# A graph layer and a routed feed-forward layer on one core: sums over partitions by column groups, a third turning bank, 106-row transfers in two pieces, and a later wait for reloads

**Trace summary.** The page is one execution under the profiler, slowest core; times in us unless marked ns, Lnnn a source line. Parts: engine busy times, 40 slices in busy tenths (PEclk is TensorE's granted clock), DMA queues, the critical chain, the costliest instruction groups (busy, mean ns, idle before and its releaser), DMA issues.

```text
span 1610.9 us, 36408 instructions
## 1 busy us (share of the span) xinstructions
PE 1167.9 (72%) x7640; PEld 629.2 (39%) x7648; DVE 1078.0 (67%) x2594; ACT 894.4 (56%) x1939; POOL 984.4 (61%) x1254
## 2 busy tenths in 40 slices
PE   4989899999666555655556565676666339999975
PEld 2545444444322222222222222234444226676741
DVE  6776326666677576777878777656657975777626
ACT  3455455555645444444445544437666787788810
POOL 6223177676777777777777777777777006766400
PEclk9999999999979788889978878879999759999975
DMA  6445278877888888888888889888888527777548
GB/s 208 144 146 170 84 229 276 266 232 253 271 277 276 269 253 248 258 290 293 303 294 298 297 270 302 253 242 252 251 248 243 212 87 234 244 234 238 145 168 299
DMA packets 140572, 384.92 MB, mean 239 GB/s; under 512 B 22286, under 2 KB 22416, under 8 KB 140452
## 3 DMA queue, kind: packets, MB, share of 16 engines
q0 software_dynamic: 76416, 250.05, 51.6%
q1 hardware_dynamic: 63508, 132.49, 22.9%
q10 hardware_dynamic: 528, 1.05, 0.2%
HBM read 323.78 MB, written 59.72 MB: 238 GB/s over the span
## 4 chain that ended last, share of the span: by engine, by line
PE 42%; POOL 22%; issue 16%; DMA 9%; DVE 4%; ACT 3%; POOLq 2%; DVEq 0%; SPq 0%; ACTq 0%
POOL work L642 22%; PE ps L912 14%; PE ps L1013 12%; DMA work<-table,work 7%; PE ps L1106 6%; PE ps L1117 3%; PE ps L1108 3%; POOLq L637 2%; ACT slots L827 1%; ACT wparts L817 1%; DMA work<-in_x 1%; PE ps L958 1%; PE ps L1179 1%; PE ps L1153 1%; DVE slots L1650 1%
## 5 line engine op out<-in xcount | busy, mean ns | idle before, releaser
L642 POOL DMA_INDIRECT work<-table,work x832 | 792.6, 953 | 290.6 <-issue 235.3
L1013 PE MATMUL ps<-work 128*128 x2056 | 560.8, 423 | 329.2 <-DMA work<-table,work 314.2
L1013 PEld LDWEIGHTS ps<-work 128*128 128x128 f16 x2056 | 213.7, 104 | 566.4 <-issue 416.6
L770 ACT ACTIVATE work<-work,ones 128x512 f16<-128x512 f16 x259 | 185.4, 716 | 300.4 <-PE ps L1016 300.0
L764 ACT ACTIVATE work<-iota_row,work 128x128 f16<-128x128 f32 x1040 | 331.3, 390 | 31.6 <-ACT work L770 23.9
L912 PE MATMUL ps<-wparts,slots 128*128 128x512 f16 x1176 | 273.0, 383 | 17.9 <-DVE slots L1300 11.8
L701 POOL DMA_INDIRECT slots<-x_d,betab x114 | 110.0, 965 | 139.5 <-DVE betab L1580 70.9
L912 PEld LDWEIGHTS ps<-wparts,slots 128*128 128x128 f16 x1176 | 112.1, 99 | 140.1 <-DVE slots L1300 14.3
L1382 DVE TENSOR_SCALAR inv<-ps 128x1 f32 (+2 forms) x49 | 7.8, 158 | 233.3 <-PE ps L1016 227.5
L1106 PE MATMUL ps<-work,wparts 128*128 x456 | 155.3, 381 | 0.9 <-ACT wparts L856 0.3
L856 ACT COPY wparts<-ps 128x1024 f16<-128x1024 f16 x114 | 115.2, 1011 | 38.6 <-PE ps L1117 37.4
(11 more groups left out here) (281 smaller groups left out, 1536.5 us busy)
## 6 DMA issues: line engine op xcount, KB each, us to landing
work<-in_x SPq DMA_DIRECT2D x96, 256.0 KB, 2.9
work<-in_w_t SPq DMA_DIRECT2D x48, 512.0 KB, 4.2
work<-table,work POOLq DMA_INDIRECT x832
table<-work SPq DMA_DIRECT2D x48, 256.0 KB, 2.0
x_d<-work SPq DMA_DIRECT2D x48, 256.0 KB
x_d<-slots SPq DMA_DIRECT2D x48, 256.0 KB
slots<-x_d SPq DMA_DIRECT2D x48, 256.0 KB
out_x<-slots SPq DMA_DIRECT2D x48, 256.0 KB
```

The source lines that it names most:

```text
L642: pool.indirect_dma_start(out=gath[:, g % GRING, w, :], out_offset=None, in_=table[:, :], in_offset=bass.IndirectOffsetOnAxis(ap=idx_all[: ...
L770: act.activation(hot[:, slot, :, :], away[:, slot % 2, :, :], ACT.Relu, bias=ones[:, 0:1], scale=-1.0).then_inc(c_hot, 1)
L1013: pe.matmul(ps[:, ds(bank, 1), :], hot[:, s, w, :], gath_row[:, ds(at + (2 * w + half) * D, D)].unsqueeze(1), start=False, stop=True, skip ...
```

**Starting point.**

| what | value |
|---|---|
| time, median of 3 runs | 1616.33 us (1616.28 to 1617.91) |
| profiled execution | 1613.05 us, span 1610.9 us |
| busy in the span | PE 1167.9, DVE 1078.0, ACT 894.4, POOL 984.4 us |
| 20 to 185 us (first stage), PE busy | 153.0 of 165 us |
| 395 to 1200 us (gathers), PE and POOL busy | 496.2 and 609.7 of 805 us |
| 1290 to 1330 us (maps), PE and ACT busy | 14.4 and 33.6 of 40 us |
| 1525 to 1550 us (sums), PE busy, granted clock | 23.0 of 25 us, 0.74 |
| 1570 to 1611 us (mix and output), PE busy, clock, DMA | 21.5 of 41 us, 0.50, 299 GB/s |

**Task.**

```python
x = x + gnn(layernorm(x), src, dst, ...)      # x: 6250 x 512 f32, 106250 edges sorted by dst
x = x + ffn(layernorm(x), gate, w1, w2)       # 16 experts, FF = 256, top 2

# gnn: agg = segment_sum(x[src], dst); neigh = agg / max(degree, 1)
#      h = x @ W_self + b_self + neigh @ W_neigh; layer norm; PReLU; + x
# ffn: top 2 of 16 experts per token
#      h      = silu(x @ w1[e]^T)                      per routed token
#      h_mean = sum over the tokens of e of h / count  (one row of 256 per expert)
#      y_mean = h_mean @ w2[e]^T                       (one row of 512 per expert)
#      out    = softmax(top 2 logits) mixed over y_mean rows
```

**Change tried.** The last tile's 106 rows are stored and reloaded as 96 and 10 rows (its first load from `x` stays whole). The first stage turns into three PSUM banks, two tiles ahead; lists made beside it use fewer banks and are handed over in two halves. ScalarE no longer makes distances and one-hots for steps that do not exist; the positions of the first 32 tiles are summed one step earlier, into bank 6; 22 instead of 16 one-hot matrices stand ahead of the copy of the last turned tile. The 32 products of `sums` with a column of ones become 8 products with a stationary 32-column pattern (one column of ones) in four column groups, followed by a copy and four transposes. The last additions wait for 28 reloaded tiles at first, and for the other 21 at tile 24.

```diff
-LOW_FIRST = 16
+LOW_FIRST = 22
-POS_AT = (5, 0)
+POS_AT = (6, 0)
+EVEN = TAIL - TAIL % 16
+PIECES = ((0, EVEN), (EVEN, TAIL - EVEN))
+def pieces_of(rows):
+    return PIECES if rows == TAIL else ((0, rows),)
+        XBANKS, ZBANK = (0, 1, 7), 2
...
# sync: store_table; load_x1 and store_out in the same way
-                sp.dma_start(table[i * P:i * P + r, :], tb[0:r, i % HALF, :]).then_inc(a_st[i % HALF], 16)
+                for a, n in pieces_of(r):
+                    sp.dma_start(table[i * P + a:i * P + a + n, :], tb[a:a + n, i % HALF, :]).then_inc(a_st[i % HALF], 16)
...
-            sp.wait_ge(c_away, STEPS + 3)
-            sp.wait_ge(c_hot, STEPS + 2)
+            sp.wait_ge(c_away, STEPS)
+            sp.wait_ge(c_hot, STEPS)
...
+                for a, n in pieces_of(rows):
+                    sp.dma_start(slots[a:a + n, ds(i, 1), :], x1_d[ds(i * P + a, n), :].unsqueeze(1)).then_inc(
+                        f_back if i < RAW else f_late, 16)
...
# scalar
+            turned_high(0)
+            normal(2)
             for i in range(TILES):
-                turned_high(i)
-                if i + 2 < TILES:
-                    normal(i + 2)
+                if i + 1 < TILES:
+                    turned_high(i + 1)
+                if i + 3 < TILES:
+                    normal(i + 3)
                 if i:
                     neigh_high(i - 1)
...
-                    act.wait_ge(c_hot, k + 2)
-                    distance(k + 3, (s + 3) % 2)
-                    one_hots(k + 2, (s + 2) % HOTS)
+                    if not late or k + 3 < STEPS:
+                        act.wait_ge(c_hot, k + 2)
+                        distance(k + 3, (s + 3) % 2)
+                    if not late or k + 2 < STEPS:
+                        one_hots(k + 2, (s + 2) % HOTS)
...
# tensor
-                     LIST_AT[2] + 1: lambda: edges_of_steps(2, 4), LIST_AT[3]: ends,
+                     LIST_AT[2] + 2: lambda: edges_of_steps(2, 4), LIST_AT[3]: ends,
...
-                if i >= 2:
-                    pe.wait_ge(a_lo, i - 1)
+                if i >= 3:
+                    pe.wait_ge(a_lo, i - 2)
...
             turn_x(0)
+            turn_x(1)
             for i in range(TILES):
-                if i + 1 < TILES:
-                    turn_x(i + 1)
+                if i + 2 < TILES:
+                    turn_x(i + 2)
                 project(i)
...
-                    if late and k == STEPS - 2:
-                        pe.wait_ge(d_xt, k - LATE)
+                    if late and k == STEPS - 3:
                         place(0)
...
-            for c in range(FF // P):
-                for e in range(EXPERTS):
-                    last = pe.matmul(ps[:, 7, c * EXPERTS + e:c * EXPERTS + e + 1], sums[:, e, c * P:(c + 1) * P], ones[:, 0:1],
-                                     start=True, stop=True)
+            for r in range(2):
+                for j in range(4):
+                    e = 8 * r + 2 * j
+                    last = pe.matmul(ps[32 * j:32 * j + 32, 7, :], same[:, 4 * r, :],
+                                     sums[:, e:e + 2, :].rearrange("p a f -> p (a f)"), start=r == 0, stop=r == 1)
             last.then_inc(g_sum, 1)
             for q in range(4, 6):
                 turn_weights(q)
+            pe.wait_ge(g_row, 1)
+            for n in range(4):
+                last = pe.transpose(ps[:, 6, n * P:(n + 1) * P], y16[:, n * P:(n + 1) * P], ident[:, :])
+            last.then_inc(g_col, 1)
...
# vector; distances() too is cut in two halves, and turned_low runs one tile ahead
             dve.wait_ge(g_sum, 1)
-            ln.link(dve.tensor_tensor(means[:, :, :], ps[:, 7, 0:2 * EXPERTS].rearrange("p (c e) -> p c e", c=2),
-                                      shares[:, :].unsqueeze(1).to_broadcast([P, 2, EXPERTS]), ALU.mult))
+            dve.tensor_copy(y16[:, :], ps[:, 7, :]).then_inc(g_row, 1)
+            dve.wait_ge(g_col, 1)
+            turned_sums = ps[:, 6, :].rearrange("p (m c j r) -> p m c j r", m=2, c=2, j=4)
+            by_row = lambda a: a.rearrange("p (r j m) -> p r j m", r=2, j=4)
+            for c in range(FF // P):
+                last = dve.tensor_tensor(by_row(means[:, c, :]), turned_sums[:, :, c, :, 0:2].rearrange("p m j r -> p r j m"),
+                                         by_row(shares[:, :]), ALU.mult)
+            ln.link(last)
...
-            dve.wait_ge(f_back, 16 * TILES)
+            dve.wait_ge(f_back, 16 * RAW)
...
-            rounds(dve, mix)
+            with dve.Fori(0, RAW // UNROLL) as it:
+                mix(it, UNROLL, P)
+            dve.wait_ge(f_late, 16 * (TILES - RAW + 1))
+            with dve.Fori(RAW // UNROLL, ROUNDS) as it:
+                mix(it, UNROLL, P)
+            mix(ROUNDS, 1, TAIL)
```

More of the change, by code:

```diff
@@ L324, in build @@
         a_stat, a_xs, a_t, a_hi, a_lo, a_mm, a_zhi, a_z = [sem(f"a_{n}") for n in ("stat", "xs", "t", "hi", "lo", "mm", "zhi", "z")]
-        b_cmp, b_cnt, b_later, b_jb, b_hit, b_fin, b_idx, b_rel, b_row, b_done = [
-            sem(f"b_{n}") for n in ("cmp", "cnt", "later", "jb", "hit", "fin", "idx", "rel", "row", "done")]
+        b_cmp, b_cnt, b_later, b_jb, b_hit, b_fin, b_idx, b_rel, b_row, b_done, b_half = [
+            sem(f"b_{n}") for n in ("cmp", "cnt", "later", "jb", "hit", "fin", "idx", "rel", "row", "done", "half")]
         w_max, w_tr, w_diag, w_bc, w_scale, w_hi, w_lo = [sem(f"w_{n}") for n in
@@ L353, in build @@
         f_back = sem("f_back")
-        g_share, g_stack = sem("g_share"), sem("g_stack")
+        g_share, g_stack, g_row, g_col, f_late = [sem(n) for n in ("g_share", "g_stack", "g_row", "g_col", "f_late")]
         v_link, r_link, k_link, p_link, q_link = sem("v_link"), sem("r_link"), sem("k_link"), sem("p_link"), sem("q_link")
@@ L480, in _ @@
             for b in range(HALF):
-                sp.wait_ge(a_st[b], 16 * len(range(b, TILES, HALF)))
+                sp.wait_ge(a_st[b], 16 * (len(range(b, TILES, HALF)) + (b == 0)))
             load_res(0, 0)
@@ L512, in load_x1 @@
             def load_x1(i, rows):
-                sp.dma_start(slots[0:rows, ds(i, 1), :], x1_d[ds(i * P, rows), :].unsqueeze(1)).then_inc(f_back, 16)
+                for a, n in pieces_of(rows):
+                    sp.dma_start(slots[a:a + n, ds(i, 1), :], x1_d[ds(i * P + a, n), :].unsqueeze(1)).then_inc(
+                        f_back if i < RAW else f_late, 16)
             def load_w2(e):
@@ L546, in store_out @@
                     sp.wait_ge(g_x, ready(i))
-                    sp.dma_start(out[ds(i * P, rows), :], slots[0:rows, ds(i, 1), :]).then_inc(g_out, 16)
+                    for a, m in pieces_of(rows):
+                        sp.dma_start(out[ds(i * P + a, m), :], slots[a:a + m, ds(i, 1), :]).then_inc(g_out, 16)
             rounds(sp, store_out)
-            sp.wait_ge(g_out, 16 * TILES)
+            sp.wait_ge(g_out, 16 * (TILES + 1))
         @block.gpsimd
@@ L629, in _ @@
             for b in range(HALF):
-                pool.wait_ge(a_st[b], 16 * len(range(b, TILES, HALF)))
+                pool.wait_ge(a_st[b], 16 * (len(range(b, TILES, HALF)) + (b == 0)))
             pool.wait_ge(b_done, 1)
@@ L726, in turned_high @@
                     act.wait_ge(a_mm, i - HALF + 1)
-                act.copy(xt[:, i, 0, :, 0:r], ps[:, i % 2, :].rearrange("p (c n) -> p c n", c=CHUNKS)[:, :, 0:r]
+                act.copy(xt[:, i, 0, :, 0:r], ps[:, XBANKS[i % 3], :].rearrange("p (c n) -> p c n", c=CHUNKS)[:, :, 0:r]
                          ).then_inc(a_hi, 1)
@@ L734, in neigh_high @@
                     act.wait_ge(a_st[i % HALF], 16 * (i // HALF))
-                act.activation(tb[0:r, i % HALF, 0:D], ps[0:r, 2 + i % 2, :], ACT.Copy, scale=2.0 ** -ZBITS).then_inc(a_zhi, 1)
+                act.activation(tb[0:r, i % HALF, 0:D], ps[0:r, ZBANK + i % 2, :], ACT.Copy, scale=2.0 ** -ZBITS).then_inc(a_zhi, 1)
             normal(0)
@@ L741, in _ @@
                 act.activation(wnp[:, 0, c, :], wn[:, c, :], ACT.Copy, scale=wscale[:, 0:1]).then_inc(w_hi, 1)
+            turned_high(0)
+            normal(2)
             for i in range(TILES):
-                if i == TILES - LIST_TILES:
+                if i + 1 == TILES - LIST_TILES:
                     act.wait_ge(b_done, 1)
-                turned_high(i)
-                if i + 2 < TILES:
-                    normal(i + 2)
+                if i + 1 < TILES:
+                    turned_high(i + 1)
+                if i + 3 < TILES:
+                    normal(i + 3)
                 if i:
@@ L759, in _ @@
             for b in range(HALF):
-                act.wait_ge(a_st[b], 16 * len(range(b, TILES, HALF)))
+                act.wait_ge(a_st[b], 16 * (len(range(b, TILES, HALF)) + (b == 0)))
             def distance(k, par):
@@ L930, in tiles_of_steps @@
                 pe.wait_ge(b_later, 1)
-                pe.matmul(ps[:, 7, 0:STEPS], ones[0:NJ, :], later[0:NJ, :], start=True, stop=True).then_inc(b_jb, 1)
```

(43 more changed lines are left out.)

**Forecast.** The middle was taken as bound by GpSimd's 832 indirect gathers and, like the expert loop, unchanged. Seven additive savings before, between and behind them, about -29 us from 1616.3, gave 1587 us, range 1576 to 1598.

**Outcome.** The kernel now needs 1.8% less time.

The kernel after takes 1586.73 us (median of 4 runs, 1586.06 to 1591.06), the one before 1616.3 us beside it (1614.97 to 1617.91). The ratio is 0.9822, 95% interval 0.9808 to 0.9836. The profiled execution took 1586.61 us with a span of 1584.0 us, 26.9 us less than the span before; the rest of the 29.6 us between the medians is the profiled execution of before, which was 3.3 us under its own median.

The account below looks back on a forecast made before the run.

Parts of the forecast that it names:

- Sums: Stage adding over partitions after the experts: 64 one-column passes taking 11.51 us become a 5 us form, -6 us.
- Clock behind the sums: First group of products with w2 after the experts: TensorE's clock should be high there, -1.5 us.
- Front: First stage, before the gathers: a third bank and turning two tiles ahead take about half of TensorE's 11.8 us waits, -6 us.
- Table store: Store of the 106-row tile before the gathers, 6.54 us: as 96 + 10 rows it lands some 4 us sooner, -4 us.
- Maps: Between gathers and experts: 22 one-hot rows instead of 16 ahead of the last tile's copy close ScalarE's hole, -4 us.
- The earlier sum of positions: Between gathers and experts: summing the first 32 tiles' positions earlier frees VectorE by at most 1 us, within a -4 us figure.
- Reloads: Before the final additions: without waiting for the last reloaded tile they start when the mixing weights are ready, -3 us.
- Last store: Kernel end: the 106-row output transfer, 5 us at about 50 GB/s or less, is split, -4.5 us.
- The strongest way to the other side: Changed pace and colliding DMA phases lengthen the gather stage by more than 32 us, giving 1620; slower by over 0.2%: chance 0.02.

**Why the prediction was right, and where it was off.**

The prediction was 1587 us, by seven parts that were taken as additive and came to 29 us; measured were 1586.73 us and 29.6 us less. The parts did add up: the gathers (1054.5 and 1055.2 us) and the expert loop (213.3 and 213.5 us) kept their lengths, so what was won before them and behind them reached the end. The main cause of the gain is the new form of the sums over partitions. That stage fell from 13.2 to 5.1 us, and the products with w2 behind it from 10.6 to 9.2 us; with the old form put back alone both came back (13.1 us, and 1.6 us more in the first group with w2), and the kernel took 1598.8 us instead of 1586.7.

That the sum came out to within 0.3 us is luck in part. The front was put 3.1 us too high and the sums 2.0 us too low, and the two profiled executions differ by 26.9 us and not 29.6, since that of the kernel before was 3.3 us under its median.

- **Sums: right in kind, low in size (-6 said, -8.0 measured).** The prediction set its estimate of 5 us for the whole new stage, which measured 5.1, against the 11.51 us of the old products alone. The stage runs up to the first product with w2 and was 13.2 us long; the small products behind the sums stand in both. Most of the gain is due to the four column groups: with all eight products in one group they took 7.07 us instead of 1.97, and the stage 10.2 us.
- **Clock behind the sums: right (-1.5 said, -1.4 measured).** The granted clock was 0.61 over the old products with one column each and 0.56 in the group with w2 behind them, 1.00 in the same stretches now. With the old sums put back the first group took 3.51 us again instead of 1.92. It is not made sure of by the new form: in one of twelve traces with wide products the group ran at a granted clock of 0.64 and took 2.94 us.
- **Front: mis-sized (-6 said, -2.9 measured).** The step that failed was that half of TensorE's 11.8 us of waiting for VectorE's split of the turned tile would come off. That wait went altogether, but 7.2 us of others came in its place, for the scaled tile two ahead (4.8 us) and for VectorE's end of the projection (2.4 us). The third bank named as the means is not the cause: with two banks and the new order the kernel took 1586.4 us; with the old order too, 1593.1 us, and its last table store was issued 3.5 us later than the mean of eleven kernels with the new order.
- **Table store: right (-4 said, -4.6 measured).** With that store alone in one transfer it took 6.54 us again instead of 1.96 and the kernel 1593.5 us.
- **Maps: right in sum (-4 said, -3.6 measured).** With 16 one-hot rows instead of 22 ahead of the copy of the last turned tile, the stretch was 3.4 us longer and TensorE waited 4.2 us for ScalarE. The earlier sum of positions was put at 1 us at most; VectorE waited 0.7 us there before the change, but 4.2 us in a run of the kernel with this part alone put back. So the wait can be longer than the prediction's bound; how much of it reaches the time these runs do not settle.
- **Reloads: right (-3 said, -2.8 measured).** With all reloads waited for ahead of the first addition VectorE stood 3.3 us instead of 1.0, and the end shifted with it: 39.7 us from the first addition to the end in both.
- **Last store: right (-4.5 said, -4.4 measured).** With the output of the 106-row tile alone in one transfer the tail at 41 to 51 GB/s was back, and the last addition was 15.2 instead of 11.0 us from the end.
- **The strongest way to the other side**, a gather stage over 32 us longer, did not come: it changed by 0.6 us.

Not settled is how much of the front's 2.9 us is due to the change in any one execution: the issue of the last table store ranged over 4.8 us (186.7 to 191.5) in eleven traces with the same order, the profiled execution of the kernel after was among the early ones (188.3), and the kernel before, at 191.2 us, lies within that range.

**What to carry to other kernels.**

Where stages with different limits follow each other, a change in many places is summed stage by stage, each from the wait that ends last there, and a removed wait is priced less what waits next behind it. A reduction over partitions by products with one column each was slow twice here, in itself and in the clock that it left behind; a stationary column of ones, a wide moving operand and several column groups were the better form even with a copy and transposes behind them. A last tile whose rows do not divide by 16 deserves a look at its transfers, above all where it stands alone at a boundary of stages: 106 rows were fast as 96 + 10, and slowest cut in the middle.

**What the runs showed of the hardware.**

- One table store of 106 rows of 2 KB took 6.54 us; as 96 + 10 rows it took 1.96 us, but as 53 + 53 rows 10.91 us. At the end of the kernel the one transfer moved at 41 to 51 GB/s and the two of 53 rows at 25. More pieces can be slower.
- GpSimd took 1694 ns for a 128x128 half-precision compare and multiply with a scalar per partition, VectorE 297 ns: 5.7 times. It did not slow VectorE beside it (1802 ns for one map in both kernels).
- Sixteen single-precision passes of 512 columns took 1.97 us in four column groups and 7.07 us in one.
- 64 passes with one column each left the granted clock at 0.56 for the 3.5 us behind them, though TensorE was recorded busy for 12.4 of 13.5 us; with them put back it was 0.54. Behind the wide products the same group ran at 1.00 in the kernel after, and at 0.64 in one of twelve traces.
